# Expert rows gathered by block from token numbers per slot, instead of scattered into slots

## The diff under test

The slots are no longer written. The affine rows are stored to DRAM in token order, and each block's rows are gathered, by two indirect DMAs of 128 rows, with a list of token numbers per slot. That list, and the gate per slot, come from products: a slot's number is cut into its low 7 bits and the rest; ScalarE makes a mark of the low part (128 wide), VectorE a mark of the high part times the token number and times the gate (2 x 78 wide), and TensorE sums their products over all tokens in one bank. The turned rows of the first loop stay in SBUF and serve Q and K too; V and the logits come from one product 264 wide; ScalarE normalises there instead of VectorE. The rope's sums move from VectorE to GpSimd. The split form of the expert products begins at block 13 instead of 11.

```diff
-SPLIT_FROM = 11
+SPLIT_FROM = 13
+def groups_at(u):
+    g = 2 * (u - FIRST_USE)          # FIRST_USE = 3
+    return range(g, g + 2) if 0 <= g < NG else ()     # NG = 16
 # SyncE
-        for i in range(ZN):
-            sp.dma_start(rows[:, i * ZT * ROW:(i + 1) * ZT * ROW], zero).then_inc(s_zfill, 16)
+        for k in range(0, NT, 8):
+            sp.wait_ge(s_zn, k + 8)
+            sp.dma_start(rows.rearrange("(k p) d -> p k d", p=P)[:, k:k + 8, :], z[:, k:k + 8, :]).then_inc(s_zst, 16)
-                load_rows(t + 2, p)
-                load_gates(t + 1, q)
 # GpSimd
-        for t in range(NT):
-            pool.wait_ge(s_zn, t + 1)
-            pool.indirect_dma_start(slots, bass.IndirectOffsetOnAxis(ap=pos[:, 0, t:t + 1], axis=0),
-                                    z[:, t, :], None).then_inc(s_sc1, 16)
...
+        def rope_sum(n):
+            c, x = n // 2, n % 2
+            t0 = token_chunk(c)
+            pool.wait_ge(s_rp, 3 * (n + 1))
+            pool.wait_ge(s_qkr, n + 1)
+            for j, op in enumerate((ALU.subtract, ALU.add)):
+                dst = qk[:, 2 * x + j, t0:t0 + TC]
+                nc.gpsimd.tensor_tensor(dst, dst, rope_t[n % 2][:, j, :], op).then_inc(s_rope, 1)
+        def gather_rows(t):
+            if t >= 2:
+                pool.wait_ge(s_btr, t - 1)
+            for a in range(BH):
+                pool.indirect_dma_start(zb[t % 2][:, a, :], None, rows,
+                                        bass.IndirectOffsetOnAxis(ap=slot_token[:, BH * t + a:BH * t + a + 1], axis=0)
+                                        ).then_inc(s_zb[t % 2], 16)
+        for n in range(2 * NC):
+            rope_sum(n)
+            if n == 2 * NC - 4:
+                pool.wait_ge(s_tk, 1)
+                pool.wait_ge(s_zst, 16 * (NT // 8))
+                gather_rows(0)
+                gather_rows(1)
         for k in range(4 * NC):
+            if k % 4 == 0 if k < 8 else (k - 8) % 3 == 0:
+                gather_rows(t)
+                t += 1
             split(k)
 # ScalarE
+        def low_marks(g):
+            if g >= 2:
+                act.wait_ge(s_mk, g - 1)
+            for i in range(GRP):          # GRP = 4
+                k = GRP * g + i
+                ins = nc.scalar.activation(low_mark[g % 2][:, i, :], iota[:, 0:P], ACT.Abs,
+                                           bias=keep[:, k // NT, k % NT:k % NT + 1])
+            ins.then_inc(s_far, 1)
+            act.wait_ge(s_far, g + 1)
+            nc.scalar.activation(low_mark[g % 2], low_mark[g % 2], ACT.Relu, scale=-1.0, bias=1.0).then_inc(s_lo1, 1)
 # TensorE
+                ins = mm(bank[V_BANK[t % 4]][:, 0:D + E], xnT[t][:, c, :], wvl[:, c, :], start=(c == 0), stop=(c == DC - 1))
+        def slot_sums(g):
+            pe.wait_ge(s_lo1, g + 1)
+            pe.wait_ge(s_hi1, g + 1)
+            for i in range(GRP):
+                ins = mm(bank[1][:, 0:2 * SLOTS], low_mark[g % 2][:, i, :],
+                         high_mark[g % 2][:, i].rearrange("p v s -> p (v s)"),
+                         start=(g + i == 0), stop=(g == NG - 1 and i == GRP - 1))
+            ins.then_inc(s_mk, 1)
+        for n in range(2 * NC):
+            products(n)
+            for g in groups_at(n):
+                slot_sums(g)
...
 # VectorE
+        def high_marks(g):
+            if g >= 2:
+                dve.wait_ge(s_mk, g - 1)
+            for i in range(GRP):
+                c, k = divmod(GRP * g + i, NT)
+                for v, value in enumerate((token_no[:, k:k + 1], gates[:, c, k:k + 1])):
+                    ins = V.tensor_scalar(high_mark[g % 2][:, i, v, :], counts, place_hi[:, c, k:k + 1], value,
+                                          ALU.is_equal, ALU.mult)
+            ins.then_inc(s_hi1, 1)
         for n in range(2 * NC):
+            if n == FIRST_USE + NG // 2 - 1:
+                dve.wait_ge(s_hi1, NG)
             rope(n)
-            if n > 0:
-                rope_sum(n - 1)
+            for g in groups_at(n + 1) if n else (*groups_at(0), *groups_at(1)):
+                high_marks(g)
+            if n == FIRST_USE + NG // 2:
+                dve.wait_ge(s_mk, NG)
+                dve.wait_ge(s_lo1, NG)
+                V.tensor_copy(slot_token[:, :], bank[1][:, 0:SLOTS]).then_inc(s_tk, 1)
+                V.tensor_copy(slot_gate[:, :], bank[1][:, SLOTS:2 * SLOTS]).then_inc(s_gs, 1)
```

More of the change, by code:

```diff
@@ L38 @@
 BH = BLK // P
-ROW = D + 1
+GRP = 4
+NG = 2 * NT // GRP
+FIRST_USE = 3
 EPS = 1e-5
@@ L49 @@
 C_ALL = C_MSK + E * NT
+SLOTS = BH * NBLK
 NPAIR = NH
@@ L68 @@
 TILE_BANK = (4, 7)
+V_BANK = (0, 1, 4, 5)
 QK_BANKS = ((2, 3), (4, 5), (6, 7))
@@ L72 @@
 EP = 2 * HC + 2 * DC
-ZT = 6
-ZN = NBLK * BLK // P // ZT
 CLIP_GATE, CLIP = 20.0, 10000.0
@@ L119, in token_tile, with place_of @@
     return token_chunk(k // 4) // P + k % 4
-SPLIT_FROM = 11
+def place_of(t):
+    return 8 * (t % ST // 4) + 4 * (t // ST) + t % 4
+def groups_at(u):
+    g = 2 * (u - FIRST_USE)
+    return range(g, g + 2) if 0 <= g < NG else ()
+SPLIT_FROM = 13
 EARLY, EARLY_STEP = 14, 2
@@ L149, in sem @@
         return ctx.enter_context(nc.semaphore(name))
-    slots = nc.dram_tensor("slot_rows", [NBLK * BLK, ROW], F32, kind="Internal").ap()
+    rows = nc.dram_tensor("token_rows", [TOK, D], F32, kind="Internal").ap()
     slot_out = nc.dram_tensor("slot_out", [NBLK * BLK, D], F32, kind="Internal").ap()
@@ L186, in program @@
     cnt_i = sb("cnt_i", [P, E], I32)
-    keep = sb("keep", [P, 2, NT])
+    slot_token = sb("slot_token", [P, SLOTS], I32)
+    slot_gate = sb("slot_gate", [P, SLOTS])
+    keep = slot_gate[:, 0:2 * NT].rearrange("p (c t) -> p c t", c=2)
     with nc.sbuf_tensor("r3", [P, 8400], F32) as r3:
@@ L214, in program @@
     attn, _ = cut(r1, 0, NT, D)
-    z, _ = cut(r2, 0, NT, ROW)
+    z, _ = cut(r2, 0, NT, D)
     up1, n = cut(r2, 0, 2 * DC, H)
     dn1, n = cut(r2, n, HC, D)
-    w_up, w_dn, zb, gb, yb = [up0, up1], [dn0, dn1], [None] * 2, [None] * 2, [None] * 2
+    w_up, w_dn, zb, yb = [up0, up1], [dn0, dn1], [None] * 2, [None] * 2
     for i in range(2):
@@ L245, in program @@
     kT = [turned[:, 2 + i, :] for i in range(2)]
-    zero, _ = cut(qk_flat, 2 * TOK, ZT * ROW)
     wq_nat, n = cut(r3, 0, 3 * DC, D)
@@ L253, in program @@
     b_b, n = cut(r3, n, D)
-    xn, xnT, rope_t = [None] * 2, [None] * 2, [None] * 2
+    xn, rope_t = [None] * 2, [None] * 2
     for i in range(2):
         xn[i], n = cut(r3, n, D)
-        xnT[i], n = cut(r3, n, DC, P)
+    wvl, n = cut(r3, n, DC, D + E)
     for i in range(2):
@@ L267, in program @@
     bw, n = cut(r3, n, E)
+    iota, n = cut(r3, n, P + 1)
+    rwg = wvl[:, :, D:D + E]
+    xnT = [x_all[:, k, :].rearrange("p (c i) -> p c i", c=DC) for k in range(NT)]
+    chunk_xnT = [x_all[:, 4 * c:4 * c + 4, :].rearrange("p k (c i) -> p c k i", c=DC) for c in range(NC)]
+    low_mark, high_mark = [None] * 2, [None] * 2
     n = 2 * DC * D
     assert n >= 2 * 2 * TC // 2
-    rope_tab, yn, ynT = [None] * 2, [None] * 2, [None] * 2
+    rope_tab = [None] * 2
     rope_tab[0], n = cut(r3, 0, 2, TC)
     rope_tab[1], n = cut(r3, n, 2, TC)
[L273 to L276, removed]
+    n += 3 * DC * D
+    for i in range(2):
+        low_mark[i], n = cut(r3, n, GRP, P)
+    high_mark[0], _ = cut(r3, 4 * TC, GRP, 2, SLOTS)
+    high_mark[1], _ = cut(r3, n + DC * (D + E) + 4 * TC, GRP, 2, SLOTS)
     hT, x2c, sil, hid, eprm, high = [None] * 2, [None] * 2, [None] * 2, [None] * 2, [None] * 2, [None] * 2
@@ L303, in program @@
     gsum, n = cut(scratch, n, NBLK)
+    bits, n = cut(scratch, n, 2, NT, dt=I32)
+    token_no, n_ = cut(qk_flat, 2 * TOK - 2 * TC, NT)
+    place_hi, n_ = cut(qk_flat, n_, 2, NT)
     sc = [pb(f"sc{i}", [P, HALF])[:, :] for i in range(2)]
@@ L312, in program @@
     s_x = [sem(f"x_in{i}") for i in range(4)]
-    s_zero, s_zfill, s_idb = sem("zero_tile"), sem("slots_zeroed"), sem("ident_bf")
+    s_idb, s_iota = sem("ident_bf"), sem("counting_row")
     s_wtr, s_wcp = sem("weights_turned"), sem("weights_copied")
@@ L319, in program @@
     s_gl, s_ge, s_pick, s_pre = sem("gate_logit"), sem("gate_exp"), sem("picks"), sem("prefix_counts")
-    s_pos, s_sc1, s_g2, s_sc2 = sem("positions"), sem("scatter1"), sem("gate2_written"), sem("scatter2")
-    s_yn, s_ytr, s_yT = sem("qkv_xn"), sem("qkv_xn_turned"), sem("qkv_xnT_copied")
+    s_pos, s_nlo, s_far, s_lo1, s_hi1, s_mk, s_tk = (sem(nm) for nm in (
+        "positions", "minus_low_digits", "distances", "low_marks", "high_marks", "marks_multiplied", "slot_tokens"))
+    s_zst, s_gs = sem("rows_stored"), sem("slot_gates")
     s_qkm, s_vm, s_vc, s_qkr, s_rope = sem("qk_product"), sem("v_product"), sem("v_copied"), sem("qk_read"), sem("rope_done")
-    s_wide, s_wqk = sem("rope_rows_spread"), sem("qk_weights_sorted")
+    s_wide, s_wqk, s_wv = sem("rope_rows_spread"), sem("qk_weights_sorted"), sem("v_weights_sorted")
     s_rtm, s_rtc, s_hi, s_lo = sem("rope_table_turned"), sem("rope_table_copied"), sem("high_part"), sem("low_part")
```

(286 more changed lines are left out.)

26 lines of the change are left out of this document (2 added, 24 removed).

## The computation

```python
xn = layernorm(x)                                # 2 x 2048 tokens, 256 wide
# attention: 16 heads of 16, rope on q and k, softmax
q, k, v = split(xn @ w_qkv.T)
attn = softmax(rope(q) @ rope(k).T) @ v @ w_out.T
# mixture of 8 experts, 2 picked per token
xf = layernorm(xn) * ln_g + ln_b
gate, idx = softmax_of_top2(xf @ router_w)
moe = sum over e of gates[:, e] * expert_e(xf)   # expert: layernorm, gated MLP 256-1024-256
out = x + attn + moe
```

## The kernel as it stood

| what | us |
| --- | --- |
| time, median of 3 runs | 2404.82 (2404.44 to 2405.09) |
| profiled execution, its own time | 2406.74 |
| its span | 2404.9 |
| TensorE busy | 2298.3 (96%) |
| first scatter issued | 105.82 |
| granted TensorE clock from 180 to 200 | 0.50 of full speed |
| one VectorE operation on 39 columns (L1378) | 0.18 |
| one ScalarE normalisation of a tile (L751) | 0.50 |

### Its profile

One profiled execution on the slowest core, in us unless ns is written; L12 is line 12 of the kernel. 1 busy time (PEld: TensorE's weight loads), 2 busy tenths in 40 slices (PEclk: granted clock), 3 DMA queues, 4 the chain that ended last, 5 costly groups with the idle time before them and its releaser, 6 DMA issues.

```text
span 2404.9 us, 40742 instructions
## 1 busy us (share of the span) xinstructions
PE 2298.3 (96%) x13942; PEld 1361.3 (57%) x13942; DVE 1784.5 (74%) x3863; ACT 1589.2 (66%) x2137; POOL 605.2 (25%) x502
## 2 busy tenths in 40 slices
PE   5797999999999999999999999999999999999999
PEld 4546888988888888843333333333333333333335
DVE  6785775788888888767777777777777777777754
ACT  3631111433333333379999999999999999999993
POOL 1176771645444444300000000000000430440000
PEclk9898999999999999999999999999999999999999
DMA  7037885756545545302022202202240540551002
GB/s 279 23 135 262 288 312 196 217 173 200 178 157 179 183 164 180 110 12 34 3 32 34 30 6 34 34 2 34 34 97 8 69 59 12 69 69 27 8 2 70
DMA packets 140945, 241.46 MB, mean 100 GB/s; under 512 B 24256, under 2 KB 107104, under 8 KB 137568
## 3 DMA queue, kind: packets, MB, share of 16 engines
q1 hardware_dynamic: 118544, 196.03, 28.7%
q0 software_dynamic: 19840, 41.73, 7.0%
q10 hardware_dynamic: 2384, 1.40, 0.2%
HBM read 184.51 MB, written 54.07 MB: 99 GB/s over the span
## 4 chain that ended last, share of the span: by engine, by line
PE 83%; DVE 8%; issue 4%; POOL 3%; DMA 1%; ACT 0%; DVEq 0%; ACTq 0%; SPq 0%; POOLq 0%
PE bank L1167 21%; PE bank L1136 20%; PE sc L1152 13%; PE bank L1082 11%; PE sc L1066 5%; PE sc L1069 4%; PE bank L1066 2%; DVE sc L1454 2%; PE bank L1069 1%; PE sc L936 1%; POOL slot_rows L555 1%; DVE small L1484 1%; POOL slot_rows L561 1%; DVE bank L1438 1%; DVE r L1458 1%
## 5 line engine op out<-in xcount | busy, mean ns | idle before, releaser
L855 ACT ACTIVATE r<-sc 128x1024 f32<-128x1024 f32 x1024 | 991.4, 1026 | 32.2 <-PE sc L1152 32.2
L1577 DVE TENSOR_REDUCE small<-bank 128x1 f32<-128x512 f32 x980 | 628.4, 682 | 0.1
L1574 DVE CUSTOM_DVE_ANT_0 r<-bank,r 128x512 f32<-128x512 f32 x490 | 338.9, 692 | 289.4 <-PE bank L1136 285.0
L1167 PE MATMUL bank<-r 128*17 128x512 f32 x4096 | 539.1, 598 | 2.2
L829 ACT ACTIVATE r<-r 128x512 f32<-128x512 f32 x156 | 98.5, 632 | 562.1 <-DVE r L1442 562.1
L1152 PE MATMUL sc<-turned 50*128 50x512 f32 x2048 | 459.7, 406 | 4.0 <-issue 1.7
L1136 PE MATMUL bank<-turned 48*128 48x512 f32 x980 | 422.8, 441 | 0.0
L628 POOL TENSOR_TENSOR up_low<-r,up_high 128x1024 fp32r<-128x1024 f32 x112 | 266.1, 2378 | 344.3 <-ACT up_high L817 344.2
L864 ACT ACTIVATE r<-bank 128x512 f32<-128x512 f32 x490 | 293.8, 600 | 74.7 <-PE bank L1136 74.0
L1136 PEld LDWEIGHTS bank<-turned 48*128 48x128 f32 x980 | 176.9, 185 | 206.3 <-ACT r L864 184.7
L1066 PE MATMUL sc<-h_parts,up_high 128*128 128x256 f32 x1344 | 258.4, 291 | 27.1 <-DVE r L1458 27.1
(11 more groups left out here) (206 smaller groups left out, 2805.1 us busy)
## 6 DMA issues: line engine op xcount, KB each, us to landing
r<-in_L_ffn_W_dram SPq DMA_DIRECT2D x78, 1024.0 KB, 6.8
r<-in_L_ffn_Wo_dram SPq DMA_DIRECT2D x39, 1024.0 KB, 5.6
turned<-qk_parts SPq DMA_DIRECT2D x168, 128.0 KB
slot_rows<-qk SPq DMA_DIRECT2D x13, 771.0 KB, 14.9
r<-slot_rows SPq DMA_DIRECT2D x39, 256.0 KB, 5.6
slot_out<-r SPq DMA_DIRECT2D x39, 256.0 KB, 2.2
qk_parts<-r POOLq DMA_DIRECT2D x32, 256.0 KB, 5.2
qk_parts<-qk POOLq DMA_DIRECT2D x32, 256.0 KB, 4.6
```

The costliest lines, as they stand in the source:

```text
L855: nc.scalar.activation(pexp[kt % 2][s], sc[s], ACT.Exp).then_inc(s_exp, 1)
L1167: ins = mm(bank[6][j * 32:j * 32 + VW, :], vbuf[p][r][:, kt, :], pexp[kt % 2][s][:, r * 512:(r + 1) * 512], start=(kt == 0), stop=(kt == S ...
L1574: V.tensor_tensor_reduce(junk, bank[BANK[use]], size[:, c % 2], 0.5, -3.0e38, ALU.add, ALU.max, accum_out=dst).then_inc(s_mr, 1)
L1577: V.tensor_reduce(dst, bank[BANK[use]], AX_X, ALU.max).then_inc(s_mr, 1)
```

## Timing with the edit

The edit cost 0.76% of the run time.

The changed kernel takes 2423.35 us (median of 3 runs, 2422.66 to 2425.59) against 2404.82 us before: ratio 1.0076, 95% interval 1.0059 to 1.0093. It is slower by about 0.8%, outside the forecast range of 2390 to 2411 us.

A forecast was written before the change was run, and what follows sets the result against it. A serial routing and scatter chain was taken to bound the opening, TensorE the rest. Gains of about 5 and 2 us, less 3.2 and about 1, were netted at 3 to 4 us: 2401 us, range 2390 to 2411.

The forecast's parts named there:

- the later split: Expert blocks 11 and 12 stay in the slow form, 21.2 against 19.6 us, costing 3.2 us in all.
- The opening: Before the first expert block: without the scatter chain, the first expert product starts near 191 to 192, gaining about 5 us.
- The products that sum token numbers and gates: In the opening: these slot sums start at about 116, after ScalarE has normalised the 32 rows.
- The eight steps behind: In the opening: each a Q/K product, 3.4 to 3.8 us, plus two groups of sums at 1.6 us, about 7 us.
- The slower outcome that was named: In the opening: marks take 0.5 us each beside rope sums, steps cost 10 us, time about 2416 us; slower 0.21.
- The clock at the first products: First sixteen expert products take about 3.5 us instead of 5.27, without the idle wait; about 2 us gained.
- The gathers among GpSimd's splitting: In the expert blocks: gathers mixed with GpSimd's splitting cost about 1 us.
- The forecast net gain: Whole kernel: opening and clock gains less the later split and gathers, 3 to 4 us net.

## Review

### Why the prediction was wrong

**The main cause.** The start of the split form (three products of high and low parts in place of float32) was moved from block 11 to block 13. The loading of the operands of the attention's first maxima products, 18 transfers, hangs on the same constant: GpSimd issues it in the second split block, behind that block's four low parts, now in block 14. The maxima products have a constant of their own, `EARLY = 14`, and it stayed. So TensorE stood for 15.16 us ahead of block 14; after the wait the granted clock was 0.50 from 502.7 to 506.0, and the stretch from the down product of block 11 to that of block 13 (a block's second product, behind its up products) grew by 17.3 us in all. With the maxima moved to block 15 the changed kernel took 2405.66 us, against 2406.63 us of the kernel before beside it; with the load alone moved one block forward, it took 2408.14 us and the wait was 0.98 us; and the kernel before, with only the new block number for the split, took 2424.22 us. Each of these runs contradicts the idea that the gathers or a generally late GpSimd made the loss: the first two keep the gathers and lose the stall, the third has the stall without them.

**The step that failed** is the one on the later split. It priced blocks 11 and 12 in the slow form, "3.2 us in all", and put nothing for any wait. That price was right: the two blocks grew by 3.6 us in the changed kernel, and by 3.2 us with the constant alone. But the step looked only at what the constant does to TensorE's products, and not at what else is counted from it; the wait left out measured 15.16 us. The load is in the code with `SPLIT_FROM + 6 * p + 1`, and the wait with `EARLY`; reading both would have given the collision.

**The opening** was forecast to bring the first expert product about 5 us forward, and it came 8.2 us earlier, at 188.45 instead of 196.67. Two errors stood against each other. The products that sum token numbers and gates were put near 116 and began at 103.4, since ScalarE had its rows normalised by 101.5. The eight steps behind, each a Q or K product and two groups of these sums, were priced at 7 us and took 8.1 us (121.18 to 129.27 in the chain, for example), because VectorE set their pace with the marks.

The slower outcome that was named, all marks at 0.5 us beside GpSimd's rope sums, steps of 10 us and a time of about 2416 us, occurred in part: two of the 16 marks of a step were held up, and a mark took 0.35 us on average. It did not decide the time, as the opening came out shorter, not longer; that the measured time lies near its figure is chance. The figure was also added up wrongly: eight steps 3 us longer would have put the first product near 215 and the time near 2425 us.

**The clock at the first products** was forecast to give back 2 us, as if the new opening left no idle wait. It gave nothing: the first sixteen records of the expert products took 5.87 us, and 5.27 before; in the two kernels with the same opening (the maxima at block 15, or the load moved forward) they took 5.35 and 5.42. What ended the opening:

```profile
182.08 4.92 POOL L575 TENSOR_TENSOR qk<-qk,r 128x512 f32<-128x512 f32 x4
184.67 0.69 DVE L1449 TENSOR_TENSOR qk<-bank,r 128x512 f32<-128x512 f32 x1 [3.56 <-POOL qk L575]
...
187.07 0.16 DVE L1471 COPY r<-prm 128x20 f32 x1
...
187.33 1.02 ACT L842 ACTIVATE r<-sc,r 128x256 f32<-128x256 f32 x2 [17.94 <-DVE r L1471]
```

and TensorE beside it (stretch, length, busy us, granted clock, then the DMA's share and GB/s):

```profile
182.00:188.40 6.40, 0.46 (x5) 0.82 0.49 186
188.40:192.00 3.60, 3.55 (x9) 0.50 0.02 5
```

From 182.0 to 188.4 TensorE was busy for 0.46 us. It waited for ScalarE's scaling of the first block's rows (L842), which waited for a small VectorE copy (L1471) behind the last rope products on VectorE; and these had waited 3.56 us for rope sums, behind four gathers on GpSimd (177.1 to 182.0). From 188.4 to 192.0 the granted clock was 0.50, the lower of its two levels, 1.2 GHz. So the new opening ends with an idle wait as the old one did, only a shorter one. From the first product to the first down product the changed kernel took 34.9 us, and 33.3 before; the two kernels with the same opening took 32.6, so this loss of 1.6 us is not shown to belong to the change. Opening and clock together were forecast at 7 us; at the first down product the gain was 6.6 us in the changed kernel and 9.1 to 9.2 in the two others. That the total came near is in part luck, as both of its terms missed.

**The gathers among GpSimd's splitting** were priced at 1 us. From the down product of block 0 to that of block 9, where the gathers run among the splitting, the growth was 0.1 us: nothing that shows. Single profiles cannot settle a price this small: the stretch took 195.0 us in the changed kernel, 194.2 in the two kernels with the same opening, 194.8 in the kernel before and 193.1 in that kernel with only the split's block number changed.

**What the change is worth without the stall.** The forecast net gain was 3 to 4 us, though its terms, about 5 and 2 gained, 3.2 and 1 lost, add up to 2.8. The changed kernel with the maxima at block 15 measured 0.9998 of the kernel before, with an interval of 0.9988 to 1.0008, about 2.9 us faster to 1.9 us slower. Its profiled span was 2400.0 us, and 2404.9 before, but that execution was the fastest of its ten, and single profiles of the same code differed by some 3 us in the float32 blocks. Whether a small gain remains is open; a gain of 4 us or more is not there.

### What to carry to other kernels

When a constant that names a stage is moved, list everything that counts from it, transfers and waits on other engines above all, and everything that does not move with it. A transfer that is issued in program order on an engine's queue is as late as the work ahead of it, whatever the transfer itself costs: here the same loads, asked for 15.7 us earlier in the sequence of blocks, took the wait from 15.2 to 1.0 us. The wait stood ahead of the whole block, though its first maxima product comes a little later: in the kernel before, 1.7 us behind the block's first product (491.78 and 490.08). By an estimate from these two times, a wait placed at that product would have hidden less than 2 us of the 15.16; no run tried it.

### What the runs showed of the hardware that was not expected

VectorE's marks (`TENSOR_SCALAR`, 128 x 78 float32, SBUF to SBUF) have a median of 0.309 us, but some took 1.3 us. The timeline of the changed kernel shows when:

```profile
115.39 0.31 DVE L1429 TENSOR_SCALAR r<-r,qk 128x78 f32<-128x78 f32 x1
...
115.62 2.50 POOL L575 TENSOR_TENSOR qk<-qk,r 128x512 f32<-128x512 f32 x2 [5.99 <-DVE r L1452]
115.62 1.34 DVE L1429 TENSOR_SCALAR r<-r,qk,gates 128x78 f32<-128x78 f32 x1
...
116.88 1.30 DVE L1429 TENSOR_SCALAR r<-r,qk 128x78 f32<-128x78 f32 x1
...
118.10 0.31 DVE L1429 TENSOR_SCALAR r<-r,qk,gates 128x78 f32<-128x78 f32 x1
```

GpSimd's two rope sums last 2.50 us together, 1.27 us each, and exactly two marks beside them are stretched, to 1.34 and 1.30 us, about the length of one sum; the next is back at 0.31. All eight pairs of rope sums that ran beside marks, from 99.05 to 158.6, show the same, so the stretched marks add about 2 us to a step. VectorE's rope products, which read PSUM and one SBUF operand, are not stretched beside the same sums:

```profile
174.44 2.50 POOL L575 TENSOR_TENSOR qk<-qk,r 128x512 f32<-128x512 f32 x2 [2.78 <-DVE r L1452]
...
175.19 0.69 DVE L1449 TENSOR_TENSOR qk<-bank,r 128x512 f32<-128x512 f32 x1 [0.90 <-PE bank L1012]
...
175.80 0.68 DVE L1450 TENSOR_TENSOR r<-bank,r 128x512 f32<-128x512 f32 x1
```

The Trainium skill, "SBUF — State Buffer", section "Who interferes with whom", says that a VectorE operation in a two-port mode, which `tensor_scalar` can enter, and a GpSimd operation lock a shared pair of ports for a whole instruction, and that a VectorE operation with at most one SBUF input, outside these modes, does not contend. The trace agrees with both as far as it goes: 1.3 us against 0.31 for the marks, 0.69 and 0.68 us for the rope products. That the marks ran in a two-port mode is inferred from their stretching; no row names the mode. No run here moved the rope sums off GpSimd, so what that would be worth to the opening is not shown.
